# Products of constants in TensorE's idle time: start, routing, and ahead of the last stage

**Trace summary.** The page is one execution under the profiler, slowest core; times in us unless marked ns, Lnnn a source line. Parts: engine busy times, 40 slices in busy tenths (PEclk is TensorE's granted clock), DMA queues, the critical chain, the costliest instruction groups (busy, mean ns, idle before and its releaser), DMA issues.

```text
span 399.9 us, 7353 instructions
## 1 busy us (share of the span) xinstructions
PE 334.9 (84%) x2180; PEld 295.3 (74%) x2180; DVE 306.0 (77%) x722; ACT 268.9 (67%) x781; POOL 235.3 (59%) x379
## 2 busy tenths in 40 slices
PE   2799999636469999999998038899999999999971
PEld 1589999515248888888886027799999989999961
DVE  2699998789338988889875028999999999999900
ACT  3579898540058787877875044788888888877750
POOL 7356663530577666666500487688888888883331
PEclk9999999955569999999999668999999999999986
DMA  4012211130211335442411111111111111110010
GB/s 157 27 30 80 64 45 41 40 118 2 79 52 54 99 114 151 125 143 90 125 54 52 52 39 35 26 35 37 32 40 41 39 49 49 45 49 15 15 46 33
DMA packets 15942, 24.20 MB, mean 61 GB/s; under 512 B 3488, under 2 KB 9632, under 8 KB 15904
## 3 DMA queue, kind: packets, MB, share of 16 engines
q1 hardware_dynamic: 11808, 15.35, 11.7%
q0 software_dynamic: 4096, 8.40, 8.2%
HBM read 15.34 MB, written 8.39 MB: 59 GB/s over the span
## 4 chain that ended last, share of the span: by engine, by line
PE 69%; POOL 9%; DVE 8%; issue 7%; ACT 3%; DMA 2%; POOLq 0%; DVEq 0%; ACTq 0%; SPq 0%
PE psum L1182 15%; PE psum L1116 4%; PE psum L1118 4%; PE psum L1117 4%; PE psum L1131 3%; PE psum L1129 3%; PE psum L1130 3%; PE psum L1164 3%; PE psum L1006 3%; POOL e L409 2%; PE psum L1175 2%; PE psum L1039 2%; PE psum L1241 2%; POOL rstd L357 2%; PE psum L1201 2%
## 5 line engine op out<-in xcount | busy, mean ns | idle before, releaser
L395 POOL DMA_INDIRECT xg<-xn_dram,SIDX x64 | 64.0, 999 | 50.5 <-DVE SIDX L843 19.6
L409 POOL DMA_INDIRECT e<-eo_dram,EIDX x64 | 62.5, 977 | 42.4 <-DMA eo_dram<-eo 25.4
L1182 PE MATMUL psum<-ident,p 128*128 128x128 f32 x512 | 64.9, 275 | 0.0
L1182 PEld LDWEIGHTS psum<-ident,p 128*128 128x128 f32 x512 | 58.4, 142 | 2.0 <-DVE p L940 0.2
L883 DVE TENSOR_TENSOR hlo<-h,hhi 128x512 fp32r<-128x512 f32 x64 | 43.5, 688 | 20.3 <-ACT hhi L559 19.9
L557 ACT ACTIVATE h<-psum 128x512 f32<-128x512 f32 x64 | 37.7, 589 | 18.8 <-PE psum L1118 18.0
L559 ACT ACTIVATE hhi<-h 128x512 fp32r<-128x512 f32 x64 | 40.5, 633 | 2.0
L974 DVE TENSOR_TENSOR p<-qn,psum 128x1024 f32<-128x1024 f32 x32 | 37.6, 1218 | 4.9 <-PE psum L1201 4.9
L940 DVE TENSOR_TENSOR p<-qke,psum 128x1024 f32<-128x1024 f32 x32 | 38.1, 1215 | 2.2 <-ACT qke L627 2.2
L593 ACT ACTIVATE e<-e,GW 128x128 f32<-128x128 f32 x64 | 22.0, 395 | 15.5 <-DMA e<-eo_dram,EIDX 15.0
L1116 PE MATMUL psum<-xhi,W1hi 128*128 128x512 f32 x64 | 26.2, 409 | 2.8 <-DVE xlo L876 2.8
(11 more groups left out here) (183 smaller groups left out, 972.6 us busy)
## 6 DMA issues: line engine op xcount, KB each, us to landing
eo_dram<-eo SPq DMA_DIRECT2D x16, 256.0 KB, 2.4
X<-x SPq DMA_DIRECT2D x16, 128.0 KB, 2.5
xn_dram<-xm SPq DMA_DIRECT2D x16, 128.0 KB, 1.7
W1s<-w SPq DMA_DIRECT2D x8, 256.0 KB, 3.8
W2s<-w SPq DMA_DIRECT2D x8, 256.0 KB, 4.4
out<-fin SPq DMA_DIRECT2D x16, 128.0 KB, 1.7
xg<-xn_dram,SIDX POOLq DMA_INDIRECT x64, 2.7
e<-eo_dram,EIDX POOLq DMA_INDIRECT x64, 2.6
```

Source lines behind the costliest of these rows:

```text
L395: pool.indirect_dma_start(xg[i][:, j, :], None, xn_dram, bass.IndirectOffsetOnAxis(ap=SIDX[:, t * G + j:t * G + j + 1], axis=0))\
L409: pool.indirect_dma_start(e[t % 4][:, n, c, :], None, eo_dram, bass.IndirectOffsetOnAxis(ap=EIDX[:, j:j + 1], axis=0))\
L1182: ins = pe.matmul(dst, part, ident[:], start=(j == 0), stop=(j == len(parts) - 1), is_transpose=True)
```

**Timings so far.**

- time, median of 3: 401.36 us
- the profiled execution's own time: 401.8 us
- its span in the trace: 399.9 us
- TensorE (PE) busy: 334.9 us, 84%
- VectorE (DVE) busy: 306.0 us, 77%
- ScalarE (ACT) busy: 268.9 us, 67%
- GpSimd (POOL) busy: 235.3 us, 59%
- the chain that ended last: PE 69%, POOL 9%, DVE 8%, issue 7%, ACT 3%, DMA 2%

**Computes.**

```python
x = x + L0_attn(layernorm(x))   # linear attention, 16 heads of 8, elu+1, then w_out
x = x + L0_ffn(layernorm(x))    # 8 experts, top 2: rows sorted by expert, equal chunks,
                                # gelu(chunk @ W1[e]) @ W2[e] (128 -> 512 -> 128), weighed, added back
x = x + L1_attn(layernorm(x))   # per row: softmax(Q) (softmax(K)^T V), 16 heads of 8
x = x + L1_ffn(layernorm(x))    # token shift, sigmoid(xr Wr) * (relu(xk Wk)^2 Wv)
```

**Modification.** A helper issues products of two constants, `before` (a 128x128 triangle) and `ones` broadcast to 512 columns, both bf16, into PSUM bank 4. Nobody reads them, and no semaphore is raised by them. They stand at the start of TensorE's program, in the first three steps of the first pipeline, around the routing, between the first four row transposes of the experts, ahead of the last pipeline, and in its first step.

```diff
+            def keep_clock(count):
+                for _ in range(count):
+                    pe.matmul(bank[4], before[:], ones[:].unsqueeze(1).to_broadcast([P, 4, P]), start=True, stop=True)
+
+            pe.wait_ge(consts_made, 13)
+            keep_clock(8)
             pe.wait_ge(weights_in, 32)
             pe.wait_ge(consts_made, consts)
+
+            def keep_clock_a(t):
+                keep_clock({0: 1, 1: 5, 2: 2}.get(t, 0))
...
             run_steps(B, [
                 (project_out, 4), (project, 1), (sum_kv, 2), (route, 6),
-                (turn_att, 3), (turn_xn, 0), (attend, 2), (turn_xm, 5)])
+                (turn_att, 3), (turn_xn, 0), (keep_clock_a, 0), (attend, 2), (turn_xm, 5)])
 
+            keep_clock(8)
             pe.wait_ge(counts_made, 2)
...
                 .then_inc(centred_ps, 1)
+            keep_clock(16)
             for j in range(K * NT):
...
             ins.then_inc(ids_ps, 1)
+            keep_clock(12)
 
             def turn_rows(t):
...
                 for n in range(G):
                     pe.wait_ge(xg_in[i * G + n], 16 * (t // 2 + 1))
                     ins = pe.transpose(bank[i][:, n * P:(n + 1) * P], xg[i][:, n, :], ident[:])
+                    if t == 0:
+                        keep_clock(3)
                 ins.then_inc(F["xgT_ps"], 1)
...
             pe.wait_ge(F["eo"], NG)
+            keep_clock(40)
...
             def turn_x2(t):
...
+                if t == 0:
+                    keep_clock(1)
 
             def project_qk(t):
...
                 ins.then_inc(C["proj"], 1)
+                if t == 0:
+                    keep_clock(13)
```

**Effect.** Run time went down by 0.8%.

The changed kernel takes 399.27 us in the median (397.5 to 402.3) where the kernel before takes 402.39 us (401.04 to 404.75), 17 executions each. The ratio is 0.992, 95% interval 0.9899 to 0.9941: about 3.2 us less, where 5.8 us less were forecast. The median lies just inside the forecast range (393.0 to 399.3 us); that is luck, since two terms of the sum came to nothing. The profiled execution is one of the slower ones of the changed kernel: 400.97 us, span 398.6 us, 1.3 us less than the span of before.

The account below looks back on a forecast made before the run. The clock throttle, not data, was taken to set three stretches of TensorE's chain. Savings of 1.5 + 1.1 + 2.0 + 1.9 = 6.5 us, less 0.7 us, gave 395.6 us, range 393.0 to 399.3 us.

Parts of the forecast that it names:

- two terms of the sum: The sum's terms: start 1.5 us, routing's last products 1.1 us, expert products with transposes and counts 2.0 us, last stage 1.9 us.
- The start: First projections at full clock: 0.86 us saved on four products, some 0.6 us on smaller ones before them, 1.5 us.
- The routing's one-hot products: Routing's last 16 products, after their last wait, fall from 2.16 to about 1.1 us; earlier ones, paced by VectorE, give nothing.
- The first expert block: After the routing, twelve expert products save 2.4 us, 1.7 us after ScalarE's evictions; transposes and counts add 0.3 us.
- The 0.3 us: Around the routing and experts, transposes and counts at full clock add 0.3 us of saving.
- 0.7 us off for all that might not hold: Taken off the 6.5 us sum for a stretch where the clock does not hold throughout.
- The last stage: Eight products at 239.95 save 0.95 us, projections behind them about 1.0 us; GpSimd's first tiles untouched; 1.9 us in the sum.
- one gap, the one behind the 40 products: Between experts and last stage, forty products take 9.2 of 12.43 us idle, leaving about 3 us or a little less.
- The way to a slower kernel: Clock falls anyway: forty products take 17.2 us, those between gathers delay the first expert block about 4 us; 410 us.

**Why the prediction was wrong: savings counted as carried to the end.**

The main cause of the measured outcome: only the gain at the start reaches the end in every trace. What the products at the routing save is lost again at once: TensorE, done sooner with the first expert block, waits 2.47 us instead of 1.41 us for the second, the granted clock falls as this wait ends, and the second block runs mostly at half clock. What the products ahead of the last stage save, 1.2 us, is kept in some executions and lost in others, at an idle time of 1.31 us that the kernel before has as well. With the products at the start alone the kernel took 0.9948 of the time before (0.9922 to 0.9975), 2.1 us less; with those at the routing alone 1.0005, with those of the last stage alone 1.0003 (both to about 0.3% either way). All together gave 0.992 (0.9899 to 0.9941), 3.2 us less; the 1.1 us between that and the start alone are within the two intervals. With 18 more products put where the clock fell again it was 0.9868 and 0.9851 in two measurements, 5.3 and 6.0 us less.

The start. The prediction gave 1.5 us for projections at full instead of half clock. That was nearly right: from the first to the second tile's projection the trace has 3.65 us instead of 5.02 us. The measured 2.1 us is a little more, and the traces show a second gain. Without the added products full speed was there from the second tile's projections on in two traces; in two it came earlier and was lost again during them (a group of four took 1.33 and 1.39 us, at full speed 1.03 us), and in one it came only with the third tile's. So the third tile's projections started anywhere from 16.35 to 18.57 us in five traces, against 14.75 to 15.35 us in six traces with the added products. The means, 17.16 and 15.04 us, are 2.1 us apart. The Trainium skill, "TensorE: Matmul & The Clock Gate", Part 1, says that the activity window runs freely and does not start anew with the kernel, so that the same kernel has a different number of slow products from run to run; by that, these traces agree.

The routing's one-hot products. The prediction had the last 16 fall from 2.16 to about 1.1 us at full clock. That step failed: with the products at the routing alone a batch took 2.17 us while the granted clock was 1.00 and 2.16 us while it was 0.50. A product of 64 columns had been priced by the ratio of 512-column ones. Nor did the clock stay at full: in the changed kernel it fell during the first of the four batches, at 92 to 93 us. This term is 0.

The first expert block. The prediction had twelve products save 2.4 us, less 0.7 us for ScalarE's evictions, and 0.3 us for transposes and counts. The 0.3 us came (a lead over the kernel before of 1.76 us at the counts and 2.08 us ahead of the first block), and the block itself did shrink, from 5.00 to 2.86 us. But the second block waits for its split rows, which ScalarE makes only behind six passes over the first block's outputs; the idle time before it grew from 1.41 to 2.47 us, the clock fell, and eight of the twelve products of the second block took 0.43 us. The lead was 2.08 us ahead of the first block, 4.22 us behind it, 3.16 us at the second and 1.56 us behind that: less than the start alone had given. This is the main step that failed: the sum took every stretch's saving as carried to the end, with 0.7 us off for all that might not hold. From the product of the counts to the last stage's first tile it takes 145.8 to 145.9 us in three traces with the routing's products and 145.7 to 146.2 us in four without any, so of the 1.1 + 2.0 us that the prediction gave here nothing was left. With 8 more products in the idle time ahead of the second block it takes 144.5 to 144.6 us in four traces, 1.2 us less: the clock's fall was the cause, and even with the clock held less is left than predicted, as 1.06 us of the lead (4.22 to 3.16 us) go into the longer wait for the split rows.

The last stage. The prediction gave 1.9 us for the second tile. The lead rose by 1.21 us there (1.64 to 2.85 us), since VectorE's products came to be waited for in between. Then, at the idle time of 1.31 us before the next tile's head sums, the clock fell and took 1.3 us back. That idle time stands in the kernel before too, where its trace has the clock at full; in the traces with the start alone and with the routing alone the clock fell there twice. From the first tile to the third one's head products it took 29.8, 29.9, 32.3 and 32.5 us in four traces without the last stage's products, 28.7, 30.0 and 30.0 us in three with them, and 28.7 to 28.8 us in all four that had ten more products in these idle times. Whether a gap costs anything differs from execution to execution, and the one profile of before, from which the prediction was made, showed one of the better cases.

The prediction doubted one gap, the one behind the 40 products, and rightly: 2.75 us of idle time, and the clock fell at 232.6 us, soon after it. The 13 products in the following step then restored it before the second tile, so it cost nothing in this trace. In three other traces the clock fell before the first tile already; the 13 then ran until the second tile's turn, which came 7.7 to 7.9 us behind the first instead of 7.1 us, but the first tile's head products were not later for it (11.7 to 11.8 us behind the first tile in all seven traces with these products, 12.9 us in the kernel before).

The way to a slower kernel, in which the added products run at half clock and delay what follows, did not come about: the 40 ran at 0.22 us each (8.79 us in all) and ended before the rows they stood ahead of, and the twelve between the gathers took 0.81 us for three, with the first expert block 2.08 us earlier than before.

One thing stays open. With the routing's products and the 8 ahead of the second block, but nothing at the start, the time was 1.0006 (0.9977 to 1.0035); with the last stage's and its ten, 0.9998 (0.997 to 1.0025). Their traces show the clock held and 1.2 and 1.1 us saved in these stretches against the kernel before. On top of the start the same fillings brought 0.9894 and 0.9866. Why the medians of the first two do not show their saving is not known. The spread of the executions is not smaller with the products at the start (4.1 and 4.8 us from the fastest to the slowest) than in the kernel before (3.7 to 5.6 us), so the start alone does not explain it. One profile of each kernel says little here: the changed kernel's own lies 1.7 us above its median, and in it 3 us of the last products ran at half clock, as in the profile of before; in the five traces where that happens the time from the third tile's head products to the last products is 129.4 to 129.6 us, in the six others 128.0 to 128.6 us.

**What to carry to other kernels.**

Filler products that hold TensorE's clock pay only as far as the clock also holds through the idle times behind the stretch they speed up: a faster stretch can lengthen the next wait, and the clock can fall there. Before pricing a stretch at the higher clock, look for a row of the same form of product at both clocks; small ones may not change at all. And where the clock falls at an idle time in some executions and not in others, one trace of the kernel before is not enough to price it: compare the same stretch in several.

**What the runs showed of the hardware.**

- The granted clock read 1.00 during the first 13 us of the kernel before, while products took twice their later time: four projections 1.72 us at 9.20 us, 0.86 us at 13.67 us. At the very start the durations tell the level, not the PEclk column.
- 128x512 products of two bf16 constants took 0.22 us at full clock (40 in 8.79 us) and about 0.43 us at half (the first 8 in 3.60 us), nearly as the fp32r products of the experts do (0.23 and 0.43 us).
- 128x128x64 f16 products of the one-hots took 0.125 us from start to start at either level (a batch of 16 in 2.16 to 2.18 us).
- The clock fell behind an idle time of 1.31 us in some executions and not in others; in the kernel before it fell 3 us into the long one, after 223.0 us. In the changed kernel it fell at 92 to 93 us, during the one-hot products, and stood at 0.50 from 93 to 101 us with TensorE busy for 7.48 of these 8 us.
- Executions of these kernels spread over 2.5 to 5.6 us (401.0 to 406.7 us for the kernel before), more than what most parts of the change are worth.
